# Quantised attention product and LoRA layer: 16-bit integer quantisation straight into the ring, row sums apart, roots on GpSimd, LoRA A behind block 0

**Profiler page.** The page is one execution under the profiler, slowest core; times in us unless marked ns, Lnnn a source line. Parts: engine busy times, 40 slices in busy tenths (PEclk is TensorE's granted clock), DMA queues, the critical chain, the costliest instruction groups (busy, mean ns, idle before and its releaser), DMA issues.

```text
span 1121.1 us, 12189 instructions
## 1 busy us (share of the span) xinstructions
PE 1012.9 (90%) x4727; PEld 476.7 (43%) x4727; DVE 586.6 (52%) x794; ACT 311.1 (28%) x265; POOL 161.7 (14%) x187
## 2 busy tenths in 40 slices
PE   1566789969989999999999899979999999999996
PEld 1423334425444444444444344435554444444443
DVE  6575558887855456546524678587826005014010
ACT  3564373042203114214131455232203003003000
POOL 1000110010111301401510001020111302102200
PEclk9987999989999999999999899989999999999998
DMA  8955746266764624544699846266665115104001
GB/s 371 315 166 172 300 178 241 113 179 132 177 190 155 221 95 163 170 182 140 187 344 218 308 151 225 75 172 135 119 176 183 71 38 189 46 37 150 9 28 37
DMA packets 132712, 183.80 MB, mean 164 GB/s; under 512 B 104384, under 2 KB 104384, under 8 KB 120128
## 3 DMA queue, kind: packets, MB, share of 16 engines
q1 hardware_dynamic: 119040, 126.64, 38.2%
q0 software_dynamic: 12480, 52.44, 13.0%
q10 hardware_dynamic: 1152, 4.19, 0.9%
HBM read 128.72 MB, written 29.36 MB: 141 GB/s over the span
## 4 chain that ended last, share of the span: by engine, by line
PE 54%; DVE 16%; DMA 11%; ACT 7%; issue 7%; SPq 3%; POOL 2%; DVEq 0%; POOLq 0%; ACTq 0%
PE psum L1084 12%; PE psum L1085 12%; PE psum L1086 12%; PE psum L943 12%; DMA stage<-in_w 3%; DMA xn<-in_x 2%; PE psum L1107 2%; DMA bias_sb<-in_bias 2%; POOL x L586 2%; DVE ring L1340 2%; ACT x L850 1%; DVE stats L1245 1%; DMA lhs<-hl 1%; DVE x L1353 1%; ACT ring L708 1%
## 5 line engine op out<-in xcount | busy, mean ns | idle before, releaser
L1084 PE MATMUL psum<-ring,lhs 128*128 128x512 f16 x1024 | 389.7, 381 | 22.2 <-DMA lhs<-hl 17.9
L1085 PE MATMUL psum<-ring,lhs 128*128 128x512 f16 x1024 | 389.6, 380 | 0.0
L1086 PE MATMUL psum<-ring,lhs 128*128 128x512 f16 x1024 | 389.5, 380 | 0.0
L943 PE MATMUL psum<-ring,lhs 128*128 128x512 bf16 x1024 | 237.4, 389 | 4.2 <-DMA lhs<-hl 4.2
L1084 PEld LDWEIGHTS psum<-ring,lhs 128*128 128x128 f16 x1024 | 100.5, 98 | 145.7 <-issue 21.7
L943 PEld LDWEIGHTS psum<-ring,lhs 128*128 128x128 bf16 x1024 | 102.4, 100 | 133.0 <-issue 12.5
L1086 PEld LDWEIGHTS psum<-ring,lhs 128*128 128x128 f16 x1024 | 100.5, 98 | 121.9 <-issue 1.9
L1085 PEld LDWEIGHTS psum<-ring,lhs 128*128 128x128 f16 x1024 | 100.4, 98 | 120.2 <-issue 1.6
L1390 DVE SCALAR_TENSOR_TENSOR x<-psum,sc,x 128x512 f32<-128x512 f32 (+1 forms) x64 | 45.3, 746 | 170.3 <-PE psum L1096 169.4
L708 ACT ACTIVATE ring<-stage,sc 128x2048 f16<-128x2048 f32 x32 | 63.6, 1999 | 206.5 <-PE psum L1086 158.6
L1340 DVE SCALAR_TENSOR_TENSOR ring<-stage,sc,ring 128x2048 f16<-128x2048 f32 x32 | 76.9, 2415 | 77.5 <-ACT ring L708 77.2
(11 more groups left out here) (141 smaller groups left out, 701.9 us busy)
## 6 DMA issues: line engine op xcount, KB each, us to landing
stage<-in_w SPq DMA_DIRECT2D x38, 1024.0 KB, 6.6
stage<-in_ctx_in SPq DMA_DIRECT2D x28, 1024.0 KB, 5.4
out<-x POOLq DMA_DIRECT2D x64, 256.0 KB, 3.4
x<-in_x POOLq DMA_DIRECT2D x8, 1024.0 KB, 12.8
xn<-in_x POOLq DMA_DIRECT2D x8, 1024.0 KB, 7.0
x<-in_x POOLq DMA_DIRECT2D x4, 2048.0 KB, 13.2
lhs<-in_lora_a SPq DMA_DIRECT2D x4, 1024.0 KB, 9.9
lhs<-in_lora_b SPq DMA_DIRECT2D x4, 1024.0 KB, 6.6
```

What stands on the lines that cost most here:

```text
L943: last = pe.matmul(psum[:, t, :], lhs_q[:, k, t * P:(t + 1) * P], ring_q[:, g, j % 2, u, :], start=(k == 0), stop=False)
L1084: pe.matmul(psum[:, t, :], hi, ring[:, g, 0, u, :], start=(kk == 0), stop=False)
L1085: pe.matmul(psum[:, t, :], hi, ring[:, g, 1, u, :], start=False, stop=False)
L1086: last = pe.matmul(psum[:, t, :], lo, ring[:, g, 0, u, :], start=False, stop=False)
```

**Old kernel.**

| what | value |
|---|---|
| median of 3 runs | 1121.87 us |
| the profiled execution | 1122.65 us, span 1121.1 us |
| TensorE matmuls busy | 1012.9 us, 90% |
| VectorE busy | 586.6 us, 52% |
| ScalarE busy | 311.1 us, 28% |
| GpSimd busy | 161.7 us, 14% |
| HBM traffic | 141 GB/s over the span |

**Reference program.**

```python
def fake_quant(x, scale, zp):
    q = clip(round(x / scale + zp), 0, 255)
    return (q - zp) * scale

# attention part: x (2,1024,2048), ctx_4096 (2,2048,2048)
x = x + matmul(fake_quant(layernorm(x), s1, z1), fake_quant(ctx_4096, s2, z2))

# feed-forward part on y = layernorm(x); 8 gates, 16 LoRAs of rank 32
base    = matmul(y, kernel) + bias
A_eff   = einsum('bn,nri->bri', gate, lora_A)
B_eff   = einsum('bn,nor->bor', gate, lora_B)
delta   = B_eff @ (A_eff @ y) per group of 256 tokens
delta  += lora_B_shared @ (lora_A_shared @ y)
x = x + base + delta
```

**Change tried.** ScalarE writes the scaled and shifted values as 16-bit integers: those of context groups into the ring itself (`ring_i` is the ring seen as int16), those of x rows into one of four half buffers. One VectorE pass then clips at 255, takes 127 away and writes bf16 in the same place. For x rows that result is what is transposed; the row sum is a ScalarE pass of its own (`sum_rows`) into a spare buffer. For the context, ScalarE now waits for the ring's place, and a load into the staging buffer waits for ScalarE alone. The separate head buffers for groups 2 and 3 are gone. GpSimd computes `var ** -0.5` for pairs of tiles of batch 0 in place of ScalarE's root and VectorE's reciprocal. All of x is requested ahead of GpSimd's other work. All four parts of LoRA A are computed behind block 0, with four slots for the loads, and are copied out by ScalarE alone. In the last block of phase 1 the column term is added from tile 1 on.

```diff
+        ring_i = ring[:, :, :, :, :].bitcast(I16)
...
         def la_slot(c):
-            return slot(c % 2).rearrange("p (q i) -> p q i", q=NQ)
...
-        def q_buf(t):
-            return (slot(2), slot(3), xn[:, :])[t % 3]
...
+            return slot(c).rearrange("p (q i) -> p q i", q=NQ)
+
+        lb_slot = la_slot
+        q_slots = [v[:, h * D // 2:(h + 1) * D // 2].bitcast(BF16) for v in (hl32, xn[:, :]) for h in range(2)]
+        q_ints = [v.bitcast(I16) for v in q_slots]
+        spare_q = [ap_st[:, h * D // 2:(h + 1) * D // 2].bitcast(BF16) for h in range(2)]
...
             sp.wait_ge(x_in[1], 16)
-            load_ctx(0, 0, [0])
-            load_lora_a(0)
-            load_ctx(0, 0, [1])
-            load_head(0, 2)
-            load_lora_a(1)
-            load_head(0, 3)
+            load_ctx(0, 0, [0, 1])
             turn_q(0)
             turn_q(1)
-            load_lora_a(2)
-            sp.dma_start(ash(0), lora_as).then_inc(sh_in, 16)
+            load_ctx(0, 0, [2])
             turn_q(2)
             turn_q(3)
+            load_ctx(0, 0, [3])
+            load_lora_a(0)
+            load_lora_a(1)
+            turn_q(4)
+            load_lora_a(2)
+            turn_q(5)
             load_lora_a(3)
-            turn_q(4)
-            turn_q(5)
-            load_ctx(0, 1, [0, 1])
+            sp.dma_start(ash(0), lora_as).then_inc(sh_in, 16)
             turn_q(6)
             turn_q(7)
+            load_ctx(0, 1, [0, 1])
...
+            def root_pair(p):
+                pool.wait_ge(pair_var, p + 1)
+                pool.tensor_tensor(ROOT2, VEPS2, NEG_HALF, ALU.pow).then_inc(pair_root, 1)
...
-                if t >= 3:
-
-                    act.wait_ge(q_rows, t - 2)
-                act.activation(q_buf(t), x2[:, t, :], ACT.Relu, bias=tile_col(SHIFT1, t),
+                if t >= 4:
+
+                    act.wait_ge(q_rows, t - 3)
+                    act.wait_ge(q_turned[t - 4], 16)
+                act.activation(q_ints[t % 4], x2[:, t, :], ACT.Relu, bias=tile_col(SHIFT1, t),
                                scale=tile_col(SCALE1, t)).then_inc(relued, 1)
...
-                act.activation(hl_q[:, t % 2, :], q_buf(t), ACT.Identity, bias=ROUND_BACK,
+                    act.wait_ge(q_rows, t - 1)
+                act.activation(spare_q[t % 2], q_slots[t % 4], ACT.Identity,
                                accum_out=RSUM[:, t:t + 1]).then_inc(q_rows, 1)
...
-                s = stage[:, i % 2, :, :]
-                act.activation(s, s, ACT.Relu, bias=Z2, scale=IS2).then_inc(act_conv, 1)
...
+                if b or j >= 2:
+                    act.wait_ge(*ctx_freed(b, j, g))
+                act.activation(ring_i[:, g, j % 2, :, :], stage[:, i % 2, :, :], ACT.Relu, bias=Z2, scale=IS2).then_inc(act_conv, 1)
...
             def first_block():
 
                 half = TILES // 2
-                a_effective(0)
-                a_effective(1)
...
-                a_effective(2)
-                a_effective(3)
+                for c in range(NBLK):
+                    a_effective(c)
...
-                dve.tensor_scalar(q_buf(t), q_buf(t), 255.0, ROUND, ALU.min, ALU.add).then_inc(rounded, 1)
+                dve.tensor_scalar(q_slots[t % 4], q_ints[t % 4], 255.0, -CENTRE, ALU.min, ALU.add).then_inc(rounded, 1)
...
             def ctx_group(b, j, g):
-                i = grp1(b, j, g)
-                s = stage[:, i % 2, :, :]
                 dve.wait_ge(act_conv, act1(b, j, g) + 1)
-                dve.tensor_scalar(s, s, 255.0, ROUND, ALU.min, ALU.add).then_inc(dve_mid, 1)
-                if b or j >= 2:
-                    dve.wait_ge(*freed(b, j, g))
-                dve.wait_ge(dve_mid, b * X_USES + (g if j == 0 else j * NG + g - 2) + 1)
-                dve.tensor_scalar(ring_q[:, g, j % 2, :, :], s, -(ROUND + CENTRE), None, ALU.add).then_inc(converted, 1)
-                if j:
+                dve.tensor_scalar(ring_q[:, g, j % 2, :, :], ring_i[:, g, j % 2, :, :], 255.0, -CENTRE,
+                                  ALU.min, ALU.add).then_inc(converted, 1)
+                if b or j:
                     add_group(b, j, g)
```

More of the change, by code:

```diff
@@ L9 @@
 I32 = mybir.dt.int32
+I16 = mybir.dt.int16
 ALU = mybir.AluOpType
@@ L94, in build @@
         hl32 = hl[:, :, :].rearrange("p h d -> p (h d)").bitcast(F32)
-        ring32 = ring[:, :, :, :, :].bitcast(F32)
         KC = KT // NBLK
@@ L128, in w_first @@
             return slot(g % 2)
-        ident = xn[:, 0:P]
+        ident = bias_sb[:, 0:P]
         S1, Z1, S2, Z2 = [pats_sb[:, i:i + 1] for i in range(4)]
@@ L157, in build @@
         AMX = sc[:, 112:112 + 4]
+        NEG_HALF = sc[:, 104:106]
         def pair_cols(first, p):
@@ L179, in build @@
         rounded = sem("rounded")
+        pair_var = sem("pair_var")
+        pair_root = sem("pair_root")
         q_rows = sem("q_rows")
@@ L184, in build @@
         turned = [sem("turned0"), sem("turned1")]
+        q_turned = [sem(f"q_turned{n}") for n in range(TILES)]
         go = sem("go")
@@ L237, in build @@
         stored = sem("stored")
-        X_USES = NBLK * NG - 2
+        X_USES = NBLK * NG
         PER_B = X_USES + NBLK * (NG + 2)
@@ L251, in place1 @@
         def place1(b, j, g, maxed):
-            return first_use(b, maxed) + (g if isinstance(j, int) and j == 0 else j * NG + (g - 2))
+            return first_use(b, maxed) + j * NG + g
         def place2(b, j, m, maxed):
@@ L292, in norm_no @@
         def norm_no(b, ph, t):
-            return (2 * b + ph) * TILES - TILES // 2 + t
+            return (2 * b + ph - 1) * TILES + t
         def ring_uses(b, ph, j):
@@ L343, in turn_y @@
                 sp.dma_start_transpose(lhs[:, 1, :, t * P:(t + 1) * P], hl[:, 1, :]).then_inc(turned[1], 16)
[L345 to L349, removed]
             def load_ctx(b, j, gs):
                 for g in gs:
-                    load(grp1(b, j, g), ctx_v[b, j, g])
-            def load_head(b, g):
-                sp.dma_start(head_buf(b, g), ctx_v[b, 0, g].rearrange("p (h u) n -> p h (u n)", h=2)).then_inc(head_in[g - 2], 16)
+                    i = grp1(b, j, g)
+                    if j or g >= 2:
+                        sp.wait_ge(act_conv, act1(b, j, g) - 1)
+                    elif b:
+                        sp.wait_ge(converted, i - 1)
+                    sp.dma_start(stage[:, i % 2, :, :], ctx_v[b, j, g]).then_inc(stage_in[i % 2], 16)
             def load_lora_a(c):
-                if c >= 2:
-                    sp.wait_ge(pa_full, (c - 1) * KC)
                 sp.dma_start(la_slot(c), lora_a[c]).then_inc(la_in[c], 16)
             def load_lora_b(c):
[L368 to L371, removed]
+                sp.wait_ge(pa_full, (c + 1) * KC)
                 sp.dma_start(lb_slot(c), lora_b[c]).then_inc(lb_in[c], 16)
@@ L378, in load_gates @@
                         sp.wait_ge(ag_dram[n], 16 * (NBLK // 2))
-                    sp.wait_ge(be_full, 2)
+                    sp.wait_ge(be_full, 6)
                 else:
@@ L387, in load_first_w @@
                 if g < 2:
-                    sp.wait_ge(be_full, 6 + 2 * g)
+                    sp.wait_ge(be_full, 2 + 2 * g)
                 else:
@@ L436, in turn_next, with ctx_block @@
                 sp.dma_start_transpose(lhs_q[:, :, t * P:(t + 1) * P], q_scratch[t]).then_inc(turned[t % 2], 16)
-            def ctx_block(b, j, i0, reg):
+            def ctx_block(b, j):
                 for g in range(NG):
-                    load(i0 + g, ctx_v[b][bass.ds(j, 1), g].rearrange("a p u n -> p (a u) n"), reg + g - 1)
+                    sp.wait_ge(act_conv, j * NG + (act1(b, 0, g) - 1))
+                    h = grp1(b, 0, g) % 2
+                    sp.dma_start(stage[:, h, :, :], ctx_v[b][bass.ds(j, 1), g].rearrange("a p u n -> p (a u) n")).then_inc(
+                        stage_in[h], 16)
             def load_w(b, j, g, index):
                 src = w_v[j, g] if isinstance(j, int) else w_v[bass.ds(j, 1), g].rearrange("a p u n -> p (a u) n")
-                sp.wait_ge(converted, index(j) - 1)
+                if isinstance(j, int) and j == 0 and g < 2:
+                    sp.wait_ge(act_conv, act1(b, NBLK - 1, g + 2) + 1)
+                else:
+                    sp.wait_ge(converted, index(j) - 1)
                 if not isinstance(j, int):
@@ L485, in _ @@
                     load_ctx(b, 0, [0, 1])
[L486 to L491, removed]
-                        turn_next(b, t)
+                    for t in range(5):
+                        turn_next(b, t)
+                    load_ctx(b, 0, [2])
+                    turn_next(b, 5)
+                    load_ctx(b, 0, [3])
+                    turn_next(b, 6)
+                    turn_next(b, 7)
+                    load_ctx(b, 1, [0, 1])
                     load_gates(b)
-                    with sp.Fori(1, NBLK) as j:
-                        ctx_block(b, j, grp1(b, 0, 0), j * NG + (grp1(b, 0, 0) - 2))
+                    load_ctx(b, 1, [2, 3])
```

(179 more changed lines are left out.)

103 lines of the change are left out of this document (26 added, 77 removed).

**Forecast.** TensorE, busy 1012.9 of 1121.1 us, was taken as the bound, with batch 0's opening bound by the chain feeding it. 1121.9 - 23 (opening) - 4 (later blocks) + 1 (turn) = 1096 us, range 1083 to 1109.

**Outcome.** The kernel now needs 2.7% less time.

The changed kernel took 1092.34 us, the median of its runs, where the kernel before took 1121.96 us beside it. Three of its four runs took 1088.62 to 1092.55 us, and one took 2180.41 us, for which no cause is known and which the ratio leaves out. The ratio is 0.9726, with a 95% interval of 0.9702 to 0.9751. The profiled execution took 1092.13 us, with a span of 1090.5 us against 1121.1 us: 30.6 us less.

A forecast was written before the change was run, and what follows sets the result against it.

The forecast's parts named there:

- TensorE stands idle before tiles 4 to 7 because their rows come late: Batch 0's opening: late quantised rows were given as the cause of TensorE's second idle stretch; no separate size.
- Fewer bytes stand ahead of the first transposes: Batch 0's opening: the first transposes, waiting 11.76 us in SyncE's queue, get fewer loads ahead; no separate gain given.
- The second ScalarE pass is off the path from rows to transpose: Batch 0's opening: taking this pass off the path was to help bring block 0's end 38 us earlier; no separate size.
- The roots are off ScalarE: Batch 0's opening: taking the roots off ScalarE was to help bring block 0's end 38 us earlier; no separate size.
- The last rows near 52 us, their transposes near 62, block 0's end near 69: Batch 0's opening: forecast times, with passes of 2086 ns; block 0's end 38 us earlier than 107.27 us.
- LoRA A and B give 15 us back, and block 1 starts 23 us earlier: Behind block 0: LoRA A products cost 7 to 10 us, waiting about 6; block 1 starts near 115, not 138 us.
- The danger that the forecast named: Behind block 0: a burst of LoRA loads, parts and stores idles TensorE 40 us or more; with the turn, 1126 us.
- Blocks 1 to 3 may give 4 us: Later blocks: VectorE's first pass over each context group (1221 ns) goes; VectorE sets some of the pace, perhaps 4 us.
- Nothing changes in the rest, where TensorE bounds the time: Everything outside the opening, later blocks and the turn to batch 1: bound by TensorE, no change, no term in the sum.
- The turn to batch 1 costs 0 to 2 us: At the turn to batch 1: ScalarE's pass now waits for the ring, costing 0 to 2 us, 1 in the sum.

**Why the time came out near the forecast, by another road.**

The forecast was 1096 us in a range of 1083 to 1109; the kernel took 1092.34 us. That the total came out so near is in part luck: the forecast had 23 us from the opening, 4 us from later blocks and 1 us of cost at the turn to batch 1, and the traces have 18.8 us up to block 1's column sum, 1.2 us lost from there to batch 1, and 13.0 us gained in batch 1. The reason that it gave for TensorE's long wait was wrong.

**Main cause.** In the kernel before, TensorE stood 19.5 us at once in block 0 for the column term (its profile: L978 after VectorE's L1279). ScalarE, which works through its list in order, made a 0.67 us copy of the column sum only behind the last quantised rows (done at 82.4 us, since ScalarE waited 5.3 and 1.8 us for their statistics and scales), two context groups (4.1 us) and the row terms (5.0 us). The change puts the copy ahead of the last two row sums, at 59.8 us and not at 91.6. With only the copy's place put back the kernel took 1114.53 us, and block 1 started at 129.29 us, as before the change (129.44); in the changed kernel it starts at 105.73. With only the copy moved up in the kernel before, it took 1113.23 us, where that kernel took 1122.26. Of the 31 us about 22 hang on this one place in an order, 9 of them without any other help; the other 13 need the earlier rows as well.

**TensorE stands idle before tiles 4 to 7 because their rows come late.** This step failed. Tile 4's products were done at 73.6 us, and tile 5's rows were transposed; what was missing was the column term. Late rows mattered twice over: the copy stood behind them, and once the copy alone is early, TensorE waits 6.8 us for tile 6's transpose. The name of the releaser in the profile, a copy and not a transpose, was there to be read.

**Fewer bytes stand ahead of the first transposes.** Right. With LoRA A's first 2 MB loaded ahead again, the first transpose landed 4.8 us later, block 0 ended 5.0 us later, and the kernel took 1097.35 us.

**The second ScalarE pass is off the path from rows to transpose.** It is, and no gain from it could be measured: with the row sums back on that path, and the four half buffers kept, the kernel took 1090.36 us, ratio 0.9715 against 0.9726. The first transposes were waiting for earlier loads until 32 us anyway, and LoRA A moved by 0.9 us.

**The roots are off ScalarE.** Not tried by itself, and neither were the single VectorE pass, the four buffers or the earlier requests for x. So it stays open which of them brought the last rows from 82.4 us to 56.8. The traces show one candidate: in the kernel before, ScalarE stood 8.0 us at the third tile's row pass, since both of its two bf16 buffers were held by transposes that had not landed, and VectorE stood 8.9 us behind it. In the changed kernel neither waits for a transpose there; ScalarE waits 4.6 us for a context load. The row of the kernel before:

```profile
43.23 2.00 ACT L667 ACTIVATE hl<-xn,sc 128x2048 bf16<-128x2048 f32 x1 [8.02 <-DMA lhs<-hl]
```

**The last rows near 52 us, their transposes near 62, block 0's end near 69.** Each was 4 to 5 us too early: 56.8, 66.3 and 73.7 us, which is a lead of 33.4 us and not 38.

**LoRA A and B give 15 us back, and block 1 starts 23 us earlier.** The 15 us were right. LoRA A and B took 9.7 us back up to block 1's first products, nearly all (9.4 us) between the start of LoRA A's products and LoRA B's: 14.4 us of products and a wait of 2.1 us, where 64 products took 7.1 us before. The store of LoRA B's parts then cost TensorE 9.6 us where it cost 4.8, 14.6 us in all. The 23 us were too large by the 5 us of block 0's end: the forecast counted them at LoRA B's last copied part, 138 us in the kernel before, and there the lead is 18.8 us (137.82 to 118.99). TensorE had in fact begun block 1 ahead of that, at 129.44 us, and at this earlier point the lead is 23.7 us; that it equals the forecast is chance. The danger that the forecast named, 40 us or more of idleness behind block 0, did not come: TensorE waited 2.1 and 9.65 us there.

**Blocks 1 to 3 may give 4 us.** Not in batch 0. From block 1's column sum to the first product of phase 2 it took 103.7 us and not 104.5, a gain of 0.8 us, and even this holds a wait for the first transposes of phase 2 that fell from 9.7 to 2.0 us by another part of the change. New is the wait of 4.8 us for the column term of the last block, which is now wanted from tile 1 on and stands behind the maxima over W; one for tile results went from 1.1 to 2.7 us, and the one for block 1's column term from 4.6 to 3.0. Phase 2 of batch 0 then took 2.1 us longer, with waits for VectorE's parts of W of 7.0 us in place of 3.5; what lengthened these was not tried. VectorE's freed time (586.6 to 520.9 us busy) bought little of it back.

**Nothing changes in the rest, where TensorE bounds the time.** This step missed the start of phase 2. The column term of the last block is added from tile 1 on, so that tiles 0 and 1 are normalised and transposed earlier. With that undone the kernel took 1098.65 us and batch 1 was 7.0 us longer. The diff had it, and the sum had no term for it.

**The turn to batch 1 costs 0 to 2 us.** Wrong in sign. TensorE's 4.5 us wait for the column term is gone, and with it a stretch at the lower clock (granted 0.53 from 635 to 640 us). Batch 1 gained 13.0 us in all, 7.0 by the term's order and, by subtraction, about 6 at the turn. The early place of the two loads gave about 1 us of it (with them put back the time was 1092.40 us, the wait 0.8 us). From the chains, and not from a run, the one VectorE pass of 0.69 us in place of two, 2.46 us, shortened the way from load to column term by 1.9 us; the rest was not taken apart.

**VectorE's pass.** The pass over int16 took 690 ns where fp32 took 1221. The Trainium skill, "VectorE: DVE Perf Modes", section "Side-by-side: where the cycles go for N=2048 bf16", has about 693 ns for 2048 elements where every operand is 16-bit and both ports are used, and about 1224 ns for half that rate. The trace agrees with both figures, for int16 as the input too.

**What to carry to other kernels.**

Where the matmul engine waits for a tiny copy, look at what stands ahead of that copy on its engine, and at what that work waits for. Moving 0.67 us of work in the order was worth 9 us alone in the old kernel, the rest of the change without it was worth 8 us, and the two together gave 30. Read the releaser's name before giving a wait a cause, and cost each reordering that a diff contains, above all those outside the part that its title names. A gain from one place can be hidden behind the next wait, so test a part both ways: taken out of the new kernel, and put alone into the old one. And add a forecast up again step by step once the result is known: here its misses partly cancelled each other.

**What the runs showed of the hardware.**

An idle stretch of TensorE costs more than its length. In the kernel before, windows of TensorE (window, length, busy us and number of PE and PEld, then DVE, ACT, POOL, the granted clock, DMA share, GB/s):

```profile
80.00:90.00 10.00, 0.00 (x0) 0.00 (x0) 2.75 (x3) 9.64 (x12) 0.00 (x0) 0.50 0.88 209
90.00:100.00 10.00, 6.89 (x24) 2.77 (x25) 7.58 (x9) 4.36 (x5) 0.00 (x0) 0.65 0.79 316
```

The clock fell to 0.50, which is 1.2 GHz, during the 19.5 us of idleness, and was still low when the products came back; from 100 to 107 us it was 1.00, which is 2.4 GHz. At the start of phase 2 the same products took 0.63 us each after 9.7 us of idleness, in the kernel before, and 0.38 us after 1.95 us, in the changed one:

```profile
242.31 0.58 PE L1084 MATMUL psum<-ring,lhs 128*128 128x512 f16 x1 [9.70 <-DMA lhs<-hl]
242.69 0.63 PE L1085 MATMUL psum<-ring,lhs 128*128 128x512 f16 x1
```

```profile
222.64 0.38 PE L1074 MATMUL psum<-ring,lhs 128*128 128x512 f16 x1 [1.95 <-DMA lhs<-hl]
```

The Trainium skill, "TensorE: Matmul & The Clock Gate", section "What's actually happening", says that a monitor sets the clock by how busy the array has lately been, at full or at half rate. The two levels in these rows agree. Of the 12.3 us that TensorE was busy less, up to 5.3 us come from this and 7.0 us from LoRA A's products; why the 64 of those ahead of block 0 ran at half the pace of the others (7.06 us for 32, and 7.25 us for 64 behind block 0), where the profile has the granted clock at 1.00 both times, stays open.

Two transposes by DMA that were asked for at 20.55 us or at 25.90 us let the first product start at 32.1 and at 31.7 us: asked for early, they gained nothing while earlier loads were still moving. With 2 MB more of loads ahead of them in SyncE's queue it started at 36.9 us. The loads of x, in GpSimd's queue, were moving then too (up to 24.1 us from issue to landing), and no run tells the two apart. An instruction of VectorE or ScalarE that waited held what stood behind it: a maximum that waited for W kept a 0.77 us copy back, and TensorE for 4.8 us.
